# Routed units: one comparison per tile, queries held stationary, values for two heads at a time, and filler matmuls in TensorE's waits

### What does this kernel compute?

```python
x = x + selective_scan_small(_layernorm(x))       # unit 1
x = x + _L0_ffn_ref(_layernorm(x), ...)           # unit 2, routed
x = x + band_attention(_layernorm(x))             # unit 3
x = x + _L0_ffn_ref(_layernorm(x), ...)           # unit 4, routed
x = x + causal_attention(_layernorm(x))           # unit 5
x = x + local_transformer(_layernorm(x))          # unit 6
x = x + selective_scan_large(_layernorm(x))       # unit 7
x = x + local_transformer(_layernorm(x))          # unit 8

def _L0_ffn_ref(x, w_router, W_qkv, W_out, g1, g2, W1, W2, W3):
    ...   # idx: the CAP tokens with the highest x @ w_router, ranked
    x_sel = jnp.take_along_axis(x, idx[:, :, None], axis=1)
    h = rmsnorm(x_sel, g1)
    qkv = (h @ W_qkv.T).reshape(Bq, CAP, 3, H, HD)          # H = 16, HD = 8
    q, k, v = jnp.moveaxis(qkv, 2, 0)
    att = jnp.einsum('bqhd,bkhd->bhqk', q, k) / math.sqrt(HD)
    att = jnp.where(jnp.triu(jnp.ones((CAP, CAP), bool), 1), -jnp.inf, att)
    att = jax.nn.softmax(att, axis=-1)
    o = jnp.einsum('bhqk,bkhd->bqhd', att, v).reshape(Bq, CAP, Dq)
    x_attn = o @ W_out.T
    h2 = rmsnorm(x_sel + x_attn, g2)
    x_ff = jax.nn.silu(h2 @ W1.T) * (h2 @ W2.T) @ W3.T
    x_proc = x_sel + x_attn + x_ff
    return x.at[jnp.arange(Bq)[:, None], idx].set(x_proc)
```

### What does the change do?

In a routed unit the three comparisons of a tile become one, against all tiles up to its own, with a table that holds ones and, for the tile itself, "earlier" (a tie counts for the earlier token). The scores are computed with the unmasked queries as stationary operand and masked keys moving, in two halves of 512 columns. The softmax runs in halves, the transposes take two pairs of heads at a time, and one matmul gives the values of two heads (the value matrix has zeros between them). SiLU's table is asked for earlier, by a one-element activation. Five groups of filler matmuls (12, 8, 10, 3 and 6; identity by identity, 512 columns, into a bank that nothing reads) are put into TensorE's stream of each routed unit, and 12 into TensorE's stream of every layernorm but the first. The clearing of semaphores in a layernorm is spread over more engines, and the wait for the tables of units 6 and 8 moves from the layernorm to the consumers.

```diff
+        def keep_warm(pe, n):
+            for _ in range(n):
+                pe.matmul(k.bank[7].rearrange("p (n c) -> p n c", n=4), k.identb, k.identb.unsqueeze(1).broadcast_to([P, 4, P]), start=True, stop=True)
...
 # layernorm, TensorE (ScalarE and SyncE now clear the rest)
-            for sem in k.spent[1::2]:
+            for sem in k.spent[7::8]:
                 pe.sem_clear(sem)
+            if k.identb_in:
+                k.keep_warm(pe, 12)
...
 # tables of units 6 and 8
-    sp.wait_ge(loaded.sem, loaded.at(32))
...
                 a.begin()
+                pe.wait_ge(tables.sem, tables.at(32))
...
                 a.clear()
+                dve.wait_ge(tables.sem, tables.at(32))
...
 # routed unit, TensorE
+            k.keep_warm(pe, 12)
+            wait(pe, "ready", 2)
+            wait(pe, "match", TPB)
+            for j in range(TPB):
+                for i in range(j, TPB):
+                    mm = pe.matmul(bank[4][:, j:j + 1], MATCH[:, i, j * P:(j + 1) * P], ONE, start=i == j, stop=i == TPB - 1)
             inc(mm, "later_up")
...
             inc(mm, "hotr_up")
+            k.keep_warm(pe, 8)
             wait(pe, "h", 1)
...
-            for n in range(PAIRS):
-                pe.matmul(bank[3][:, n * CAP:(n + 1) * CAP], QB[:, 2 * n:2 * n + 2, :].rearrange("p h q -> p (h q)"), KT,
-                          start=n == 0, stop=True, skip_group_check=True)
-            inc(pe.matmul(bank[3], k.identb, MASK, start=False, stop=True, skip_group_check=True), "s_up")
+            pe.matmul(bank[3], k.identb, MASK, start=True, stop=False, skip_group_check=True)
+            wait(pe, "q", 1)
+            for r in range(2):
+                wait(pe, "kb", r + 1)
+                mm = pe.matmul(bank[3][CAP * r:CAP * (r + 1), :], QT, KB[:, PAIRS * r:PAIRS * (r + 1), :].rearrange("p h q -> p (h q)"),
+                               start=False, stop=True, skip_group_check=True)
+            inc(mm, "s_up")
             wait(pe, "v", 2)
+            k.keep_warm(pe, 10)
+            for half in range(2):
+                wait(pe, "exp", half + 1)
+                for m in (2 * half, 2 * half + 1):
+                    mm = pe.transpose(bank[(2, 6)[half]][:, m % 2 * P:(m % 2 + 1) * P], E[:, 2 * m:2 * m + 2, :].rearrange("p c t -> p (c t)"), k.ident)
+                inc(mm, "pt_up")
...
-            for h in range(HEADS):
-                mm = pe.matmul(bank[5][0:CAP, h * (HD + 1):(h + 1) * (HD + 1)], PT[:, h // 2, CAP * (h % 2):CAP * (h % 2 + 1)],
-                               V[:, h, :], start=True, stop=True)
+            for half in range(2):
+                wait(pe, ("pt_by_act", "pt_by_dve")[half], 1)
+                for m in (2 * half, 2 * half + 1):
+                    for r in range(2):
+                        n = 4 * r + m
+                        mm = pe.matmul(bank[5][0:CAP, 2 * n * (HD + 1):2 * (n + 1) * (HD + 1)], PT[:, m, CAP * r:CAP * (r + 1)],
+                                       VB[:, n, :, :].rearrange("p a e -> p (a e)"), start=True, stop=True)
             inc(mm, "pv")
+            k.keep_warm(pe, 3)
             wait(pe, "o", 1)
...
+            k.keep_warm(pe, 6)
             wait(pe, "h", 2)
...
 # routed unit, ScalarE
+            act.activation(SIL[0:1, 0, 0:1], XS[0:1, 0:1], ACT.Silu)
...
 # routed unit, VectorE
-            for j in range(1, TPB):
-                inc(dve.tensor_scalar(MATCH[:, j, 0:j * P], SCORE[:, 0:j * P], COL[:, j:j + 1], None, ALU.is_ge, ALU.add,
-                                      accum_out=PARTS[:, j, 0:1]), "pairs")
-            for j in range(TPB):
-                col, own = COL[:, j:j + 1], SCORE[:, j * P:(j + 1) * P]
-                dve.tensor_scalar(SAME[:, 0, j, :], own, col, None, ALU.is_gt, ALU.add, accum_out=PARTS[:, j, 1:2])
-                inc(dve.scalar_tensor_tensor(out=SAME[:, 1, j, :], in0=own, scalar=col, in1=BEFORE,
-                                             op0=ALU.is_equal, op1=ALU.mult, accum_out=PARTS[:, j, 2:3]), "match")
+            for h in range(HALVES):
+                ...
+                for j in tiles_of(h):
+                    inc(dve.scalar_tensor_tensor(out=MATCH[:, j, 0:(j + 1) * P], in0=SCORE[:, 0:(j + 1) * P], scalar=COL[:, j:j + 1],
+                                                 in1=EARLIER[:, SEQ - (j + 1) * P:SEQ], op0=ALU.is_ge, op1=ALU.mult,
+                                                 accum_out=AHEAD[:, j:j + 1]), "match")
...
-            inc(dve.tensor_tensor(QB, QT.unsqueeze(1).broadcast_to([P, HEADS, CAP]), HEADMASK.unsqueeze(2).broadcast_to([P, HEADS, CAP]),
-                                  ALU.mult), "qb")
+            for r in range(2):
+                inc(dve.tensor_tensor(KB[:, PAIRS * r:PAIRS * (r + 1), :], bank[6][:, 0:CAP].unsqueeze(1).broadcast_to([P, PAIRS, CAP]),
+                                      HEADMASK[:, PAIRS * r:PAIRS * (r + 1)].unsqueeze(2).broadcast_to([P, PAIRS, CAP]), ALU.mult), "kb")
```

More of the change, by code:

```diff
@@ L161, in _ @@
                 sp.sem_clear(sem)
+            for sem in k.spent[3::8]:
+                sp.sem_clear(sem)
         @block.scalar
         def _(act):
+            for sem in k.spent[1::4]:
+                act.sem_clear(sem)
             def normal(u):
@@ L209, in _ @@
                 pool.tensor_tensor(row(RSTD, q), row(VAR, q), half, ALU.pow).then_inc(rstd.sem, 1)
+    k.identb_in = True
     stats.passed(HALVES)
@@ L1545, in local_transformer @@
             units.append(gated_units(k, depth, attention[-1], groups[depth], own))
+        tables = k.count("local_tables")
         with nc.Block() as block:
@@ L2502, in routed_ffn @@
     MATCH = k.big[:, 3 * ARENA + 16:][:, 0:TPB * SEQ // 2].bitcast(BF16).rearrange("p (j t) -> p j t", j=TPB)
-    SAME = k.big[:, 4 * ARENA + 16:][:, 0:2 * TPB * P].rearrange("p (n j t) -> p n j t", n=2, j=TPB)
+    EARLIER = k.big[:, 4 * ARENA + 16:][:, 0:SEQ + TPB]
     HOTT = A[2][:, 0:TPB * CAP].rearrange("p (j r) -> p j r", j=TPB)
@@ L2506, in routed_ffn @@
     MASK = A[2][:, 2 * SEQ:2 * SEQ + BANK // 2].bitcast(BF16)
-    QB = A[3][:, 0:HEADS * CAP].rearrange("p (h q) -> p h q", h=HEADS)
-    E = A[4][:, 0:BANK].rearrange("p (c t) -> p c t", c=PAIRS)
-    PT = A[5][0:CAP, 0:PAIRS * P].rearrange("p (c r) -> p c r", c=PAIRS)
+    KB = A[3][:, 0:HEADS * CAP].rearrange("p (h q) -> p h q", h=HEADS)
+    E = A[1][:, SEQ:SEQ + BANK].rearrange("p (c t) -> p c t", c=PAIRS)
+    PT = A[5][:, 0:BANK].rearrange("p (m q) -> p m q", m=4)
     at = [0]
@@ L2519, in routed_ffn @@
     XS, XA, H, O, S2, H2, Y, SQ = (place(D)[0:CAP] for _ in range(8))
-    HT, QT, KT, OT, H2T = (place(CAP) for _ in range(5))
-    V = place(HEADS, HD + 1)[0:CAP]
+    QT, OT, H2T = (place(CAP) for _ in range(3))
+    HT = place(2, CAP)
+    VB = place(PAIRS, 2, HD + 1)
     SIL, PROD = place(NC, CAP), place(NC, CAP)
-    HEADMASK, PLACES, BEFORE = place(HEADS), place(CAP), place(P)
-    COL, RANK, PARTS, LATER = place(TPB), place(TPB), place(TPB, 4), place(TPB)
+    HEADMASK, PLACES = place(HEADS), place(CAP)
+    COL, RANK, AHEAD, BOTH = place(TPB), place(TPB), place(TPB), place(TPB)
     ONE = place(1).bitcast(BF16)[:, 0:1]
@@ L2527, in routed_ffn @@
     PEAK, INV = place(PAIRS), place(HEADS)[0:CAP]
-    names = ("loaded", "resid", "routed", "score", "col_up", "col", "match", "pairs", "later_up", "shares", "rank", "hott", "hotr_up", "hotr", "picked", "xs", "ss",
-             "rs", "h", "h_up", "ht", "qk_up", "qk", "v_up", "v", "qb", "s_up", "soft", "exp", "pt_up", "pt", "pv", "inv", "o",
+    LATER = EARLIER[:, SEQ:SEQ + TPB]
+    names = ("loaded", "resid", "routed", "score", "col_up", "col", "match", "ready", "later_up", "both", "rank", "hott", "hotr_up", "hotr", "picked", "xs", "ss",
+             "rs", "h", "h_up", "ht", "qk_up", "q", "v_up", "v", "kb", "s_up", "peak", "soft", "exp", "pt_up", "pt_by_act", "pt_by_dve", "pv", "inv", "o",
              "ot_up", "ot", "xa_up", "xa", "up", "sil", "prod", "down", "y", "spread", "added")
     c = {n: k.count("route_" + n) for n in names}
+    QUAD = PAIRS // 2
     def inc(ins, name):
@@ L2537, in wait, with of, tiles_of @@
         eng.wait_ge(c[name].sem, c[name].at(n))
+    def of(h):
+        return slice(h * BANK, (h + 1) * BANK)
+    def tiles_of(h):
+        return range(h * PER_HALF, (h + 1) * PER_HALF)
     with nc.Block() as block:
@@ L2542, in _ @@
             d = k.dram
-            for into, source in ((PLACES, d["c_places"]), (BEFORE, d["c_before"]), (MASK, d["c_ranks"]), (HEADMASK, d["c_heads"])):
+            for into, source in ((EARLIER[:, SEQ - P:], d["c_before"]), (PLACES, d["c_places"]), (MASK, d["c_ranks"]), (HEADMASK, d["c_heads"])):
                 sp.dma_start(into, source).then_inc(c["loaded"].sem, 16)
@@ L2548, in _ @@
         def _(pool):
[L2549 to L2554, removed]
+            inc(pool.memset(EARLIER[:, 0:SEQ - P], 1.0), "ready")
+            inc(pool.memset(ONE, 1.0), "ready")
+            inc(pool.memset(VB, 0.0), "ready")
+            wait(pool, "ready", 3)
```

(116 more changed lines are left out.)

### What did one profiled run look like?

One profiled execution on the slowest core, in us unless ns is written; L12 is line 12 of the kernel. 1 busy time (PEld: TensorE's weight loads), 2 busy tenths in 40 slices (PEclk: granted clock), 3 DMA queues, 4 the chain that ended last, 5 costly groups with the idle time before them and its releaser, 6 DMA issues. The chain is left out here.

```text
span 1028.9 us, 14268 instructions; the slowest of 8 cores (1016.0 to 1028.9 us)
## 1 busy us (share of the span) xinstructions
PE 714.7 (69%) x4939; PEld 422.3 (41%) x4956; DVE 629.8 (61%) x1233; ACT 416.8 (41%) x817; POOL 396.7 (39%) x336
## 2 busy tenths in 40 slices
PE   4377366745879998848987797853466647876776
PEld 1012255534423332326765476621222233664555
DVE  4698513453598783167735675377899956545633
ACT  4531122312306656536643575334333313632552
POOL 3473102101201222249901883120766617804621
PEclk9599555765889999979989899978688968988987
DMA  5870000001721000011100011001554311100010
GB/s 171 243 169 22 11 0 21 10 1 44 176 90 38 2 3 2 1 60 22 38 16 12 12 33 33 1 15 44 178 169 151 115 49 22 32 12 11 20 24 11
DMA packets 18501, 53.57 MB, mean 52 GB/s; under 512 B 3983, under 2 KB 6415, under 8 KB 17263
## 3 DMA queue, kind: packets, MB, share of 16 engines
q1 hardware_dynamic: 18431, 52.66, 18.5%
HBM read 43.73 MB, written 1.64 MB: 44 GB/s over the span
## 5 line engine op out<-in xcount | busy, mean ns | idle before, releaser
L343 POOL TENSOR_TENSOR arena<-arena 128x928 f32<-128x928 f32 (+1 forms) x48 | 106.2, 2216 | 56.7 <-DVE arena L361 40.7
L361 DVE TENSOR_TENSOR_SCAN arena<-psum,arena 128x1024 f32<-128x1024 f32 x48 | 109.3, 2278 | 6.5 <-POOL arena L343 6.5
L1497 DVE TENSOR_REDUCE causal_peak_parts<-psum 128x1 f32<-128x512 f32 (+3 forms) x152 | 91.6, 653 | 16.3 <-PE psum L1325 8.8
L2225 POOL TENSOR_TENSOR arena<-arena,w_minus_half 128x16 f32<-128x16 f32 x27 | 78.6, 2910 | 47.3 <-DVE arena L2090 47.3
L1448 ACT ACTIVATE arena<-psum 128x512 f32<-128x512 f32 (+1 forms) x152 | 74.4, 598 | 42.9 <-PE psum L1356 32.9
L303 PE MATMUL psum<-arena,m_sel 96*128 96x132 bf16 (+1 forms) x96 | 27.5, 374 | 83.2 <-DVE arena L383 57.2
L316 PE MATMUL psum<-arena,weights_first 128*128 128x132 f32 (+1 forms) x192 | 83.2, 566 | 0.0
L1749 PE MATMUL psum<-weights_layers,arena 128*128 128x512 f32 x108 | 62.7, 710 | 27.6 <-DVE arena L2079 19.3
L1987 ACT ACTIVATE arena<-psum,arena 128x128 f32<-128x128 f32 x208 | 56.6, 383 | 55.4 <-DVE arena L2106 55.4
L1268 POOL TENSOR_SCALAR_AFFINE_SELECT arena<-arena 128x128 f32<-128x128 f32 (+2 forms) x88 | 30.0, 344 | 126.7 <-ACT arena L1448 123.4
L327 ACT ACTIVATE psum<-arena,weights_later 128x1024 f32<-128x1024 f32 x32 | 35.7, 1117 | 61.4 <-DVE arena L361 61.4
(11 more groups left out here) (330 smaller groups left out, 1632.4 us busy)
## 6 DMA issues: line engine op xcount, KB each, us to landing
arena<-scan_rows_large SPq DMA_DIRECT2D x32, 512.0 KB, 3.7
arena<-scan_rows_small SPq DMA_DIRECT2D x32, 256.0 KB, 4.9
arena<-arena SPq DMA_DIRECT2D x54, 130.0 KB, 2.3
arena<-in_c_pads SPq DMA_DIRECT2D x4, 896.0 KB
arena<-causal_parts SPq DMA_DIRECT2D x18, 192.0 KB
weights_layers<-in_pack_layers SPq DMA_DIRECT2D x1, 3378.0 KB, 20.1
weights_later<-in_pack_later SPq DMA_DIRECT2D x1, 1838.5 KB, 11.5
causal_parts<-arena SPq DMA_DIRECT2D x6, 192.0 KB, 6.5
```

Of the source, the lines that this page charges most:

```text
L343: pool.tensor_tensor(inputs[:, s % 2, 0:OWN], lane(k, s % U)[:, 0:OWN], du(o)[:, 0:OWN], ALU.mult).then_inc(input_up.sem, 1)
L361: dve.tensor_tensor_scan(state[s % U], decay(s), inputs[:, s % 2], 0.0, ALU.mult, ALU.add).then_inc(scanned.sem, 1)
L1497: dve.tensor_reduce(part[:, heads[0]:heads[0] + len(heads), qt, half:half + 1].rearrange("p h a -> p (h a)"), place[:, 0:len(heads) * size ...
L2225: pool.tensor_tensor(RN[:, s4, :], SS[:, s4, :], k.minus_half[:, 0:2 * HEADS], ALU.pow).then_inc(rn_in.sem, 1)
```

### What were the times without the change?

| what | us |
|---|---|
| median of three runs (lowest 1028.88) | 1029.83 |
| profiled execution, its own time | 1030.64 |
| span of its slowest core, number 2 | 1028.9 |
| spans of the other cores | 1016.0 to 1021.2 |
| TensorE busy / VectorE busy, core 2 | 714.7 / 629.8 |
| mean granted TensorE clock, cores 2 / all | 0.835 / 0.835 to 0.854 |
| layernorm ahead of the first routed unit | 103.6 to 111.0 |
| first routed unit, from its first matmul to its last addition | 111.3 to 162.2 |
| second routed unit, likewise | 202.4 to 249.9 |

### What happened to the run time?

Change in run time: -3.9%.

The changed kernel takes 990.58 us (median; 986.06 the lowest) against 1029.36 us on the same chip: 38.8 us less, ratio 0.9611, 95% interval 0.9564 to 0.9657. The spans of the cores are 977.4 to 984.3 us (before 1016.0 to 1028.9), their mean granted clocks 0.899 to 0.909 (before 0.835 to 0.854).

What follows compares the result with a forecast made beforehand. Routed units were taken as an engine-to-engine chain, nearly all with TensorE at 1.2 GHz, the ranking bound by VectorE. 13.5 us a unit, 27 for two, plus perhaps 5 elsewhere: 1030 - 32 = 998 us, range 984 to 1014.

Steps and rivals of the forecast that it cites:

- the shorter steps: Ranking, scores, softmax and values of each routed unit: shorter steps were to save 8.5 us a unit.
- the ranking: Routed unit's VectorE compares: eight replace seven compares and sixteen short ones, saving about 4 us less 1, 3 us a unit.
- the scores: Routed unit: sixteen passes become four long ones, about as long at the slow clock but starting earlier, 2 us.
- softmax and values: Routed unit: 32 value passes become 16 and the softmax runs in halves over two engines, 3.5 us.
- the small matmuls: Routed unit's ranking: small matmuls come after the last compare instead of beside it, costing 1 us.
- The clock in the routed units: Fillers lift TensorE's clock: 5 us in picking and tail, 2 in the warm layernorm, less 2 lost to overruns.
- The picking of the 64 tokens and the tail: Routed unit: TensorE busy 3.2 and 10.5 us at 0.50; full clock would save 6.8 us, counted as 5.
- the warm layernorm: Layernorm of a routed unit: faster turns and router matmuls, 2 us.
- overruns of the fillers: Routed unit: fillers of some 0.35 us overrun their waits where they are too many, 2 us lost.
- The other layernorms and the tables awaited later: Outside the routed units: the other layernorms and later table waits give perhaps 5 us.
- The way to end slower: Clock stays low between fillers, which queue ahead of real work: some 1050 us; slower by over 2%, chance 0.03.

### Why was the prediction right, and which term was off?

The forecast was 998 us, from 1030 minus 32; measured were 990.58 us, 38.8 us less. The main cause is the shorter steps of the two routed units (one compare per tile, scores and values in fewer passes, the softmax in halves): with every filler taken out each routed unit still took 48.5 to 49.0 us instead of 58.9, which is 20.3 of the 38.4 us that units 2 to 8 gave. The ratio of that kernel is 0.9765, with an interval from 1.5% to 3.2% of gain, so the share of the shorter steps is a little over half rather than a sharp figure. The fillers brought the rest, by the clock. No run put back one of the steps alone; their parts are read from the lengths of the steps in the traces.

- **The shorter steps.** They were put at 3 us for the ranking, 2 for the scores and 3.5 for softmax and values, 8.5 a unit. Without fillers they measured 1.9, 2.5 and 4.3 us, and about 10 us a unit, with a layernorm and router 0.8 us shorter. The ranking was over-sized, because the sixteen short compares were counted at 0.35 us each: they started every 0.27 us and took 4.3 us, so VectorE's compares went from 9.1 to 6.2 us, 2.9 less and not 4. The 1 us for the small matmuls that now follow the last compare was right (1.1). The scores were under-sized: at the slow clock their four passes were to take about as long as sixteen had, and took 2.1 to 2.5 us instead of 3.6.
- **The clock in the routed units.** The picking of the 64 tokens and the tail (output, feed-forward, spread back over the tokens) were to gain 5 us at full clock, the warm layernorm 2, and overruns of the fillers to cost 2: 5 us a unit. The fillers gave 3.8 and 3.7 us. The step that failed inside this sum is the picking: TensorE was idle for 4.9 us between the first fillers and the ranking, the granted clock was back at 0.50, and the picking took 3.7 us as before. With 8 more fillers in that gap it took 2.0 us on most cores. The feed-forward gained 2 us; the spread gained 1.7 us on five cores of the first unit and nothing in the second. Layernorm and router gained 1.2 and 2.0 us, and then the first compare waited for a table load. Overruns were real: eight fillers delayed a transpose by 1.2 us, from 130.66 to 131.83 us.
- **The routed units together.** 13.5 us each was forecast; 13.7 and 14.1 were measured. That they agree so well is in part luck: the shorter steps gave over 1 us more than forecast and the clock over 1 us less.
- **The other units, the term that was mis-sized.** "The other layernorms and the tables awaited later give perhaps 5 us" was a guess without a row; band attention, causal attention and the two local transformers gave 1.3, 3.5, 3.4 and 2.4 us, 10.6 in all. Causal attention has its projections right behind the layernorm: before, they ran at 0.50, 4 matmuls in a stretch of 4 us; after, at 1.00, 15 in such a stretch. These 5.6 us are most of the 7 us by which the kernel was faster than forecast.
- **The two kinds of fillers work together.** With those of the layernorms alone the ratio was 0.9713, with those of the routed units alone 0.9709, with none 0.9765, with both 0.9611: 0.5% or so for each alone, with intervals that overlap that of none, and 1.5% for both, with one that does not. In causal attention the layernorm's 12 fillers alone were enough on some cores and not on others, in one kernel, as the granted clock of the first projections was 1.00 or 0.60. What decides it was not shown.
- **The tables.** The later wait by itself gave little: with no fillers the two local transformers were 1.3 and 0.1 us shorter than before. With the fillers in and the wait put back into the layernorm they were 3.2 and 6.3 us longer than in the changed kernel: SyncE cleared its semaphores behind the wait, TensorE's first matmul in the last unit came 8.7 us after the layernorm's start instead of 5.4, and the clock was at 0.50 again. This overstates what the later wait brought, for in the kernel before the change that matmul came after 7.0 us.
- **The way to end slower**, fillers that queue ahead of real work while the clock stays low, did not come about: the kernel without fillers is slower than with them by 1.5% of the time before. Its price was also added up wrong: 1030 us plus twice 27 us less 17 is some 1067 us, not 1050.

The Trainium skill's page "TensorE: Matmul & The Clock Gate", section "What's actually happening", says that the throttled clock is the default and that activity releases it. The traces agree: in causal attention of the kernel before, TensorE was idle for the first 4.7 us of the layernorm and the clock was 0.50 over the unit's first 12 us; in the kernel after it was 0.96 to 1.00 behind the 12 fillers.

### What carries over to other kernels?

Where a chain of small steps runs at the granted clock of 0.50, shorten the steps first: fewer compares, fewer passes and a softmax in halves gave about 10 us a unit here without any filler. Then read from windows which heavy stretch behind an idle wait runs at 0.50, and fill that wait; a filler group with an idle gap of some microseconds behind it (4.9 us here) bought the next stretch nothing, and one longer than its wait is paid for. Judge a set of fillers by the whole kernel, since leaving out those of one stage lowered the clock in the next, and look at every stage that follows a layernorm, not only at the stage that was rewritten.

### What did the runs show of the hardware that was not expected?

The clock in one stretch went with fillers far ahead of it and differed between cores of one execution: with the fillers of the layernorms alone the causal attention took 184.0 us on one core and 187.5 on another, with those of the routed units as well 183.9 to 184.1 on all eight. And there was a third value of the granted clock. Windows within the causal attention of the kernel with fillers between the compares, on core 2 and then on core 0:

```profile
280.00:300.00 20.00, 19.23 (x116) 6.82 (x119) 14.85 (x25) 12.21 (x26) 3.79 (x11) 0.81 0.10 37
300.00:320.00 20.00, 19.25 (x135) 7.42 (x128) 13.96 (x27) 11.94 (x24) 5.23 (x17) 0.81 0.01 2
```

```profile
280.00:300.00 20.00, 19.42 (x152) 7.67 (x148) 16.15 (x32) 12.18 (x26) 4.08 (x12) 1.00 0.02 5
300.00:320.00 20.00, 18.48 (x135) 6.82 (x134) 15.20 (x28) 12.09 (x25) 4.91 (x14) 1.00 0.00 1
```

Core 2 holds 0.81 where core 0 of the same die holds 1.00, and takes 197.3 us for the unit against 183.8. The Trainium skill's page "TensorE: Matmul & The Clock Gate", section "Seeing it yourself", names a peak-current limit that takes a whole die to 13/16 of the clock (0.81) once three of its cores run dense matmuls; here cores 2 and 3 of the die showed 0.81 while cores 0 and 1, at the same work, were at 1.00, and the measurement decides. Whether that limit is what these cores met, no run here shows.
